# Mixer stage: order of weight loads, selection rows, output weight splits and softplus

## The edit

The selection rows (`pick`) are gathered in the tile `el` instead of `sg`, and copied by VectorE in step 3 instead of before step 0; ScalarE's wait for them moves from the first tanh to the first softplus. The loads of weight tiles 2 and 3 are issued ahead of the rows. The output weight tiles 28 to 31 are split in steps 28 to 31, into `ring_k` and `w`, instead of in the drain, into the token buffers. In the drain the table load comes first, the softplus comes ahead of the product's high part, spread(28) and spread(29) come ahead of project_out(26), and the low part of dt comes ahead of the combine.

```diff
@@ -1468,9 +1468,18 @@
 
                 def out_part(part, o):
 
-                    if o >= DRAIN:
-                        return ph["n" + part][:, o - DRAIN, :]
-                    return ph["o" + part][:, o % 2, :]
+
+                    if o < DRAIN:
+                        return ph["o" + part][:, o % 2, :]
+                    i = 2 * (o - DRAIN) + "HL".index(part)
+                    return ring_k[:, 0, i] if i < HG else ph["w"][:, i - HG]
+
+                def out_ready(eng, part, o):
+
+                    if o < DRAIN:
+                        eng.wait_ge(ph["o_high" if part == "H" else "o_low"], o + 1)
+                    else:
+                        eng.wait_ge(ph["w_high" if part == "H" else "w_low"], 2 * MT + o - DRAIN + 1)
 
                 def product_ready(eng, q):
 
@@ -1487,13 +1496,16 @@
 
                 @whole.sync
                 def _(sp):
+                    for p in (2, 3):
+                        sp.wait_ge(ph["w_low"], 2 * (p - 1))
+                        load_mix_source(sp, p, ph[f"src{p % 2}"])
                     sp.wait_ge(ph["zeros"], 1)
                     for g in range(HG):
                         for e in range(2):
                             r = HD * g + e
-                            sp.dma_start(ph["sg"][r:r + 1, g * P:(g + 1) * P], head_mask[HDIM * e:HDIM * e + 1, :])\
+                            sp.dma_start(ph["el"][r:r + 1, g * P:(g + 1) * P], head_mask[HDIM * e:HDIM * e + 1, :])\
                                 .then_inc(ph["picked"], 16)
-                    for p in range(2, MT):
+                    for p in range(4, MT):
                         sp.wait_ge(ph["w_low"], 2 * (p - 1))
                         if p == MT - 1:
 
@@ -1552,7 +1564,7 @@
                     def project_out(o, ts=range(TT)):
                         b, j = divmod(o, MT)
                         product_ready(pe, o)
-                        pe.wait_ge(ph["o_low"], o + 1)
+                        out_ready(pe, "L", o)
                         if o == 0:
                             pe.wait_ge(ph["convd"], 4)
                         for t in ts:
@@ -1623,9 +1635,9 @@
 
                     spread(DRAIN - 1)
                     time_steps(NH - 1)
-                    project_out(DRAIN - 2)
                     spread(DRAIN)
                     spread(DRAIN + 1)
+                    project_out(DRAIN - 2)
                     project_out(DRAIN - 1)
                     spread(DRAIN + 2)
                     project_out(DRAIN)
@@ -1659,10 +1671,11 @@
 
                     def out_high(o):
                         if o >= DRAIN:
-                            act.wait_ge(ph["gate_mm"], NT)
+                            act.wait_ge(ph["gate_mm"], o - 1)
                         elif o >= 2:
                             drained(act, o - 2)
-                        act.activation(out_part("H", o), mix_out[:, o % MT, :], ACT.Copy).then_inc(ph["o_high"], 1)
+                        act.activation(out_part("H", o), mix_out[:, o % MT, :], ACT.Copy)\
+                            .then_inc(ph["o_high" if o < DRAIN else "w_high"], 1)
 
                     def softplus(h):
 
@@ -1673,6 +1686,8 @@
                         act.wait_ge(ph["dt_mm"], h + 1)
                         if h >= 1:
                             act.wait_ge(ph["dt_low"], h)
+                        else:
+                            act.wait_ge(ph["pick_ready"], 1)
                         act.activation(e, dt_bank(h)[:, :], ACT.Relu, bias=dt_top[:, half:half + 1], scale=-1.0)\
                             .then_inc(ph["e_chain"], 1)
                         act.wait_ge(ph["e_chain"], 3 * h + 1)
@@ -1741,10 +1756,10 @@
                         act.wait_ge(ph["convd"], p + 1)
                         if p >= 1:
                             act.wait_ge(ph["act_x"], p)
-                        else:
-                            act.wait_ge(ph["pick_ready"], 1)
                         act.activation(ph["sg"][:, :], ph["Xs"][:, p % RING, :], ACT.Tanh, scale=0.5)\
                             .then_inc(ph["sig"], 1)
+                        if p >= DRAIN:
+                            out_high(p)
                         if p % MT == MT - 1 and p + 1 < NT:
                             tokens_high(s // MT + 1)
                         elif q is not None and p + 1 < NT:
@@ -1752,18 +1767,15 @@
                             out_high(q + 1)
 
 
+                    act.preload_act_table_set("natural_log_exp_and_others")
                     out_high(DRAIN - 1)
                     decay(DRAIN - 1)
-                    act.preload_act_table_set("natural_log_exp_and_others")
+                    softplus(NH - 1)
                     product_high(DRAIN - 2)
-                    softplus(NH - 1)
                     time_high(NH - 1)
-                    out_high(DRAIN)
                     product_high(DRAIN - 1)
                     decay(DRAIN)
                     decay(DRAIN + 1)
-                    for o in range(DRAIN + 1, NT):
-                        out_high(o)
                     product_high(DRAIN)
                     decay(DRAIN + 2)
                     product_high(DRAIN + 1)
@@ -1848,9 +1860,7 @@
                             dve.tensor_tensor(XB[:, b, t, :], bank[OUT + t][:, :], XB[:, b, t, :], ALU.add)\
                                 .then_inc(ph["x_out"], 1)
 
-                    dve.memset(ph["sg"][:, :], 0.0).then_inc(ph["zeros"], 1)
-                    dve.wait_ge(ph["picked"], 16 * 2 * HG)
-                    dve.tensor_copy(ph["pick"][:, :, :].rearrange("p g c -> p (g c)"), ph["sg"][:, :]).then_inc(ph["pick_ready"], 1)
+                    dve.memset(ph["el"][:, :], 0.0).then_inc(ph["zeros"], 1)
                     def product_low(q):
                         dve.wait_ge(ph["cb_high"], q + 1)
                         dve.tensor_tensor(ph["cbL"][:, q % NCB, :], ph["st"][:, q % 2, :],
@@ -1864,6 +1874,11 @@
                         X_next = XB[:, (b + 1) % BATCH]
                         if s == 2:
                             dve.wait_ge(FFN["sum_pool"], BATCH * TT - 2)
+                        if s == 3:
+
+                            dve.wait_ge(ph["picked"], 16 * 2 * HG)
+                            dve.tensor_copy(ph["pick"][:, :, :].rearrange("p g c -> p (g c)"), ph["el"][:, :])\
+                                .then_inc(ph["pick_ready"], 1)
                         if first:
                             tokens_low(b, (2, 3))
                             combine(q - 1)
@@ -1908,8 +1923,8 @@
                     recur(q)
                     step_value(NH - 1)
                     skipped(q)
+                    step_low(NH - 1)
                     combine(q)
-                    step_low(NH - 1)
                     product_low(q)
                     for q in range(DRAIN, NT):
                         drive(q)
@@ -1933,22 +1948,22 @@
                                                mix_tile("H", m, p, ph["w"]).bitcast(F32), ALU.subtract).then_inc(ph["w_low"], 1)
 
                     def out_low(o):
-                        pool.wait_ge(ph["o_high"], o + 1)
+                        out_ready(pool, "H", o)
                         pool.tensor_tensor(out_part("L", o), mix_out[:, o % MT, :], out_part("H", o).bitcast(F32),
-                                           ALU.subtract).then_inc(ph["o_low"], 1)
+                                           ALU.subtract).then_inc(ph["o_low" if o < DRAIN else "w_low"], 1)
 
                     out_low(0)
                     for s, p, q, o in steps():
                         if p is not None and p + 2 < MT:
                             split_low(p + 2)
+                        if p is not None and p >= DRAIN:
+                            out_low(p)
                         if q is not None and q < DRAIN - 1:
                             pool.wait_ge(ph["cb_high"], q + 1)
                             pool.tensor_tensor(ph["cbL"][:, q % NCB, :], ph["st"][:, q % 2, :],
                                                ph["cbH"][:, q % NCB, :].bitcast(F32), ALU.subtract)\
                                 .then_inc(ph["cb_low"], 1)
                             out_low(q + 1)
-                    for o in range(DRAIN, NT):
-                        out_low(o)
                     pool.wait_ge(FFN["w_in0"], 16)
 
 
```

## The computation

```python
proj = hidden_states @ in_proj_w.T                      # 512 -> 1024
gate = sigmoid(hidden_states @ gate_proj_w.T)
conv = silu(conv_b + sum_k xp[:, k:k+L, :] * conv_w[:, k])   # 4 taps over time
X = conv.reshape(B, L, 16, 64)
dt = softplus(einsum('blhp,hp->blh', X, dt_w) + dt_b)
decay = exp(dt[..., None] * -exp(A_log))
drive = dt[..., None] * Bp * X
s = decay[t] * s + drive[t]                             # over time
y = Cp * states + Dp * X
return (y.reshape(B, L, INNER) * gate) @ out_proj_w.T   # 1024 -> 512
```

## Baseline

| | |
|---|---|
| time, median of 3 | 1521.85 us (1520.39 to 1527.22) |
| profiled execution | 1520.05 us, span 1518.2 us |
| busy over the span | PE 96%, DVE 70%, ACT 51%, POOL 32% |
| 915 to 945 us (mixer starts) | PE busy 25.91 of 30 us, clock 0.94 |
| 975 to 1180 us | PE busy 201.31 of 205 us, clock 1.00 |
| 1180 to 1210 us | PE busy 30.00, DVE 25.58, ACT 16.91, POOL 9.31 of 30 us, clock 1.00 |
| 1210 to 1230 us (drain) | PE busy 12.04, DVE 17.67, ACT 11.50, POOL 10.30 of 20 us, clock 0.86 |
| 1230 to 1250 us (drain) | PE busy 19.96, DVE 16.68, ACT 6.63, POOL 0.00 of 20 us, clock 0.88 |

### Its profile

How to read it: one execution, slowest core, us unless ns; L and a number is a source line. 1 busy time by engine, 2 the same in 40 slices (tenths; PEclk the granted TensorE clock), 3 DMA queues, 4 the chain that set the end, 5 groups by cost and what they waited for, 6 DMA issues and landing times.

```text
span 1518.2 us, 20453 instructions
## 1 busy us (share of the span) xinstructions
PE 1461.9 (96%) x6816; PEld 1016.0 (67%) x6816; DVE 1057.8 (70%) x1993; ACT 774.7 (51%) x1675; POOL 491.3 (32%) x544
## 2 busy tenths in 40 slices
PE   6899999999999999999999998999999989999998
PEld 3455555555555554478888887777777768888886
DVE  6778888888888888444554546788888884544444
ACT  2668888777778878722122123655555542121210
POOL 4566666666664330200110103333333320101010
PEclk9689999999999999999999999999999989999999
DMA  9977776676666552252000001000001014000000
GB/s 285 123 126 117 116 138 105 105 133 106 105 105 113 70 67 33 70 224 74 1 1 1 0 1 56 28 1 1 1 1 42 1 41 174 28 0 28 1 28 28
DMA packets 64984, 101.71 MB, mean 67 GB/s; under 512 B 5588, under 2 KB 26844, under 8 KB 64880
## 3 DMA queue, kind: packets, MB, share of 16 engines
q1 hardware_dynamic: 64448, 99.62, 32.2%
q10 hardware_dynamic: 432, 0.79, 0.3%
HBM read 48.59 MB, written 13.63 MB: 41 GB/s over the span
## 4 chain that ended last, share of the span: by engine, by line
PE 82%; DVE 8%; DMA 4%; ACT 2%; issue 1%; SPq 1%; POOL 0%; ACTq 0%; DVEq 0%
PE bank L1259 23%; PE bank L1275 11%; PE bank L577 7%; PE bank L1562 5%; PE bank L478 5%; PE bank L487 4%; PE bank L497 4%; PE bank L525 3%; PE bank L537 3%; PE bank L553 3%; PE bank L1522 3%; PE bank L1524 3%; PE bank L1523 3%; DVE att_E L964 2%; DMA ring_q<-halves 2%
## 5 line engine op out<-in xcount | busy, mean ns | idle before, releaser
L1335 ACT ACTIVATE ffn_h<-bank,col 128x512 f32<-128x512 f32 x96 | 66.2, 690 | 398.3 <-PE bank L1259 398.3
L1373 DVE SCALAR_TENSOR_TENSOR ffn_h<-bank,col,ffn_h 128x512 f32<-128x512 f32 x96 | 72.1, 751 | 258.6 <-PE bank L1259 258.6
L808 ACT ACTIVATE att_PT<-bank,coef 128x512 f32<-128x512 f32 x256 | 174.4, 684 | 64.6 <-PE bank L553 63.4
L1198 POOL TENSOR_TENSOR X<-X,ffn_N 128x512 f32<-128x512 f32 x28 | 35.5, 1294 | 487.8 <-DVE ffn_N L1364 487.8
L964 DVE SCALAR_TENSOR_TENSOR att_E<-bank,att_nmax,att_E 128x512 f32<-128x512 f32 x256 | 189.6, 741 | 3.0 <-ACT att_E L766 2.4
L893 DVE TENSOR_REDUCE att_nmax<-bank 128x1 f32<-128x512 f32 x256 | 174.3, 681 | 10.9 <-PE bank L525 10.5
L766 ACT ACTIVATE att_E<-bank,att_nmax 128x512 f32<-128x512 f32 x256 | 175.2, 685 | 7.0 <-DVE att_nmax L893 6.9
L537 PE MATMUL bank<-att_Ds,ring_q 96*128 96x512 f32 x256 | 170.4, 666 | 6.2 <-DVE att_Ab L959 3.4
L478 PE MATMUL bank<-X,wreg 128*128 128x512 f32 x256 | 136.4, 623 | 0.8 <-ACT X L737 0.8
L583 PE MATMUL bank<-att_PT,ones 128*32 128x512 f32 x512 | 134.7, 605 | 0.0
L577 PE MATMUL bank<-att_PT,wreg 128*32 128x512 f32 x512 | 134.7, 605 | 0.0
(11 more groups left out here) (239 smaller groups left out, 3419.2 us busy)
## 6 DMA issues: line engine op xcount, KB each, us to landing
ring_k<-halves SPq DMA_DIRECT2D x48, 256.0 KB, 5.8
att_Ds<-halves SPq DMA_DIRECT2D x48, 256.0 KB, 5.9
ring_q<-halves SPq DMA_DIRECT2D x45, 256.0 KB, 10.2
ffn_q<-wreg SPq DMA_DIRECT2D x36, 256.0 KB, 10.7
ffn_wf<-ffn_q SPq DMA_DIRECT2D x12, 768.0 KB, 8.0
X<-x SPq DMA_DIRECT2D x8, 1024.0 KB, 5.6
out<-X SPq DMA_DIRECT2D x16, 256.0 KB, 2.0
wreg<-w_gate SPq DMA_DIRECT2D x12, 256.0 KB, 3.0
```

Of the source, the lines that this page charges most:

```text
L808: act.activation(ph["PT"][:, m % NPT, :], prob_bank(m)[:, :], ACT.Exp, scale=coef[:, C_A:C_A + 1]).then_inc(ph["prob"], 1)
```

## Expected

TensorE was taken to bound the mixer, so only its standstills could give time back. The terms 5.6 + 3.9 - 0.8 = 8.7 us gave 1513.2 us, between 1509.5 and 1517.5 us.

## Timing with the edit

Run time stayed within half a per cent, down by 0.42%.

The changed kernel took 1515.29 us (median of 7 runs, 1513.91 to 1516.96) beside 1521.3 us for the kernel before in the same session. The ratio is 0.9958, 95% interval 0.9948 to 0.9968: 6.4 us less, between 4.9 and 7.9. The profiled execution has a span of 1512.1 us, against 1518.2 us.

A forecast was written before the change was run, and what follows sets the result against it.

The forecast's parts named there:

- The start: Mixer start: ScalarE's wait for weight tile 2 goes (4.1 us), and most of the clock loss (1.5 us); 5.6 us.
- The charge for the splits in steps 28 to 31: Steps 28 to 31: one GpSimd split each beside VectorE's scan and skip may hold up VectorE; 0.8 us charged.
- The drain: Mixer's end: softplus chain no longer waits, splits are gone; loss falls from 12.3 to 8.4 us, giving 3.9 us.
- The merging of the waits: In the drain: TensorE's two waits, 3.31 and 4.17 us, become one of about 5 us.
- the second slow stretch: Drain: twelve products at the lower clock after a wait, 5.17 against 2.72 us, counted as 2.4 us per wait.
- the chain of the last tiles: In the drain after the change: chain of the last tiles, 1 us of loss.
- The forecast way to the other side: Late steps: splits collide with VectorE, clock drops, 3 to 4 us a step; near 1530 us; chance of slower 0.04.

## Afterwards

### Why the forecast came near, and which terms were off

The main cause of the 6.4 us (ratio 0.9958, interval 0.9948 to 0.9968) is the start of the mixer. With weight tiles 2 and 3 loaded ahead of the selection rows and the rows' copy put off to step 3, the stretch from the first projection to the gate of step 27 went from 248.25 to 242.21 us, and the same part put in alone gave the same 6.0 us in the trace and 4.6 us (2.9 to 6.2) in the timed runs. The other half of the change (the splits moved out of the drain, and the drain's new order) nets nothing that the times show: put in alone, it took 1.0005 times the kernel before (0.9992 to 1.0018). The two edits of the start, the loads and the rows' copy, were not tried apart; the trace puts TensorE's wait of 4.09 us on the load of weight tile 2, which could be issued only at 931.70 us, behind VectorE's memset and eight small loads.

**The start, forecast at 5.6 us (4.1 of wait, 1.5 of clock): held, at 6.0 us.** The wait of 4.09 us is gone, TensorE is busy for 30.00 of the 30 us, and the granted clock is 1.00 instead of 0.94, which is 1.8 us. I had taken 1.5 of these.

**The charge for the splits in steps 28 to 31, forecast at 0.8 us: this is the term that was mis-sized, and the one that failed.** It was 3.25 us, from 39.58 to 42.83 us up to the last dt matmuls. The mechanism was named: a GpSimd split beside VectorE's skip. But I counted it once, at the silu that the drain starts with, and took the steps ahead of it to absorb theirs. They don't. Counted from the gate of step 27, VectorE's taps of the three following steps start 0.52, 1.37 and 2.23 us later than before, and the silu ends 3.24 us later. The first 0.52 us are ScalarE's added copy in step 28, which stands ahead of the first tap; then each skip adds the 0.85 us by which the split beside it stretches it (1.6 us instead of 0.75), and the silu adds 1.02 us (1.69 instead of 0.67). Nothing in between takes any of it up: VectorE had been busy for 25.58 of the 30 us from 1180 to 1210 us before the change. With the splits put behind the product's low part the skips fell from 1.6 to 0.75 us and the stretch to 40.23 us, so 2.6 of the 3.25 us were GpSimd's place in the step and not ScalarE's added copies, which stayed.

That VectorE is held, and not just slowed, can be read from the times: the skip that starts at 1189.03 ends at 1190.63 us, 0.55 us after the split has ended at 1190.08 us, so most of its usual 0.75 us was done only then. The Trainium skill, page "SBUF — State Buffer", section "SBUF: two separate sides", describes the port pair that VectorE and GpSimd share as an exclusive lock held for a whole instruction, taken on VectorE's side by, among others, operations with two inputs in SBUF, against a GpSimd operation that reads SBUF. The traces here agree: the skip, the silu and the combine have two SBUF inputs and go from 0.7 to 1.6 or 1.75 us beside a split, while the taps, with one input in PSUM, keep their 0.77 us each.

**The drain, forecast to give 3.9 us: it gave 2.9. The merging of the waits held; the sizes in the sum were off.** My sum had 3.31 + 4.17 us of waits and twice 2.4 us at the low clock before (12.3 us), and one wait of 5 us, 2.4 us at the low clock and 1 us for the last tiles after (8.4 us). Measured before: the same waits, but 1.7 and 2.3 us lost to the clock behind them, 11.5 us in all. I had taken the size of the second slow stretch for both. Measured after: one wait of 6.30 us, 1.5 us lost to the clock behind it (5.0 x 0.30) and a wait of 0.62 us ahead of the last tiles, 8.4 us in all. That this agrees with my 8.4 us is luck: the wait was longer by 1.3 us, the loss to the clock smaller by 0.9 us and the chain of the last tiles shorter by 0.4 us. The difference of the two sums, 3.1 us, is near the 2.9 us by which the drain shrank. So the waits shrank by only 0.6 us (7.5 to 6.9) and the time at the low clock gave 2.5 us. The waits ahead of the last dt matmuls (0.53 us before, 1.61 us after) lie in the late steps and are in their 3.25 us.

The long wait holds two more collisions of the same kind: GpSimd's low parts of product 26 and weight tile 27 stretch the skip of tile 27 to 1.71 us and the low part of dt to 1.75 us, about 2 us in the chain on which TensorE waits. I left them out; that they cost 2 us of the wait is read from the durations and was not tried by itself.

Moving the splits out of the drain is an exchange: with the splits put back there and all else kept, the drain took 32.83 us instead of 29.80, the late steps 39.57 instead of 42.83, and the kernel 1515.29 us (ratio 0.9969, interval 0.9956 to 0.9983), which can't be told from the changed kernel.

The sum was 5.6 + 3.9 - 0.8 = 8.7 us; by the traces it is 6.0 + 2.9 - 3.25 = 5.7 us for the mixer, and the mixer also started 0.4 us earlier, which is within the 2 us by which its start differs between profiles of kernels with the same start. The forecast way to the other side, a loss of 3 to 4 us a step with the clock falling inside the loop, did not happen: the clock stayed at 1.00 up to 1205 us.

The start alone and the late part alone make 0.997 x 1.0005 = 0.9975, a little above 0.9958 for both. The profiles show where they do not add up. Put into the kernel before, the late part made the mixer 1.0 us longer (320.52 to 321.49 us); put on top of the start, it made it 1.4 us shorter (316.26 to 314.84 us). Of these 2.4 us, 2.2 us are the clock in the drain: the old drain lost 4.0 us to it in one kernel and 5.4 in the other, the new one 2.3 and 1.5 us. What stays open is how this comes out on average: there is one profile of each kernel, the intervals of the times are some 2 us wide each way, and a gain or a loss of the late part of about 1 us is not excluded.

### What to carry to other kernels

Look where a small load stands in its queue: here eight loads of selection rows of no urgency, which themselves waited for a memset on a busy VectorE, stood ahead of the one on which the whole pipeline waited, and the new order of issue, with the rows' copy put off, was worth 6 us. Before work is moved from a drain into "idle" slots of a steady loop, count it against the engine it collides with, not against the engine it runs on: GpSimd was busy for only 31% of the time from 1180 to 1210 us, but VectorE, whose operations it holds up, for 85%. Where such work must go into the loop, put it beside operations that read PSUM: that was the difference between 3.25 and 0.65 us in these steps, of which 1 us was lost again in the drain, and the timed runs could not tell the two kernels apart.

### What the runs showed of the hardware

The same drain code took 32.69 us in one kernel and 34.39 us in another that differs only 250 us earlier. TensorE's clock explains most of it: the matmuls behind the waits take 0.63 us at the lower of its two levels (1.2 GHz) and 0.39 us at 2.4 GHz, and the number of slow ones differs from kernel to kernel, with 4.0 us of work lost in one and 5.4 us in the other. The Trainium skill, page "TensorE: Matmul & The Clock Gate", section "What's actually happening", says that the number of slow matmuls after a start varies from run to run of one kernel; the traces here are of different kernels with one profile each, so they agree (1.5 and 2.3 us of work lost behind the same wait of 6.30 us, in two kernels with the same late steps and drain) but do not show the spread of one kernel.

One longer wait can cost less than two short ones. Behind the waits of 3.31 and 4.17 us TensorE lost 4.0 us of work to the clock in one kernel, and 5.4 us in another with the same drain; behind a single one of 6.30 us it lost 1.5, 1.6, 2.0 and 2.3 us in the four kernels that have it. How much it is does not go by how long the clock was low during the wait. With the late part alone it was at 0.51 all through the last 5.7 us of the wait, and 2.3 us were lost behind it; in the changed kernel it fell only about 2.4 us into the wait (1.00 from 1211 to 1213 us, 0.54 from 1213 to 1215 us), and 1.5 us were lost.
